# A graph kernel's expert stage: histogram, places and one-hot transposes moved ahead, exponentials of three blocks asked for sooner, gathers paced by 26.5 experts

## The edit

`due` asks for the exponentials of blocks 3, 4 and 5 ahead of passes 21, 25 and 27; before, blocks 3 and 4 were taken ahead of 22 and 27 and block 5 behind all passes. The 64 histogram batches go in three bunches instead of five, ahead of blocks 0, 1 and 2. The places are made ahead of block 3 instead of block 5, and TensorE and ScalarE transpose `hot` between half passes from number 43 on, in the banks of the histogram, instead of behind all passes. The wait that holds the gathers to the experts' progress counts 398 units over 648 columns instead of 420.

```diff
-    due = (7, 12, 17, 22, 27)
-    halves = [(0, 12)] + [(2 * n + 3, 2 * n + 9) for n in due[:4]]
-    asked = [(0, 16), (16, 28), (28, 40), (40, 52), (52, HIST_BATCHES), (HIST_BATCHES, HIST_BATCHES), (HIST_BATCHES, HIST_BATCHES)]
+    due = (7, 12, 17, 21, 25, 27)
+    PACED_UNITS = (GROUPS * EXPERTS - 1) * (2 * HC + GT) - (2 * HC + GT) // 2
+    halves = [(0, 12)] + [(2 * n + 3, 2 * n + 9) for n in due[:2]]
+    asked = [(0, 28), (28, 46), (46, HIST_BATCHES)]
+    PLACES = len(asked)
+    COUNTED = 2 * due[2] + 4
+    TURNED = COUNTED + 5
...
+        lane_ps = (psC[:, :], number_ps[:, :])
+
+        def batches_at(n):
+            return range(2 * (n - TURNED), min(2 * (n - TURNED) + 2, BATCHES)) if n >= TURNED else range(0)
...
-                    n, u = divmod(k * GROUPS * EXPERTS * EXPERT_UNITS // W_LOW - LEAD, EXPERT_UNITS)
+                    n, u = divmod(k * PACED_UNITS // W_LOW - LEAD, EXPERT_UNITS)
...
-                    for k in range(*asked[j]):
-                        ones(k)
-                    if j == len(due):
+                    if j < PLACES:
+                        for k in range(*asked[j]):
+                            ones(k)
+                    if j == PLACES:
                         places()
...
+                def total():
+                    pe.wait_ge(s_one, HIST_BATCHES + 1)
+                    nc.tensor.matmul(psC[:, 0:TILES], upto[:], counts[:, 0:TILES], start=True, stop=True)
+                    nc.tensor.matmul(psC[:, TILES:HIGHS], c.ones[:], counts[:, 0:TILES], start=True, stop=True).then_inc(s_sums, 1)
+
+                def turned_hot(b):
+                    if b == 0:
+                        pe.wait_ge(s_hot, 1)
+                    if b >= 2:
+                        pe.wait_ge(s_hotT, b - 1)
+                    for t in range(4 * b, min(4 * b + 4, TILES)):
+                        last = nc.tensor.transpose(lane_ps[b % 2][:, t % 4 * P:(t % 4 + 1) * P], hot[:, t, :], c.ident[:])
+                    last.then_inc(s_hotp, 1)
...
+                            if n == COUNTED:
+                                total()
+                            for b in batches_at(n):
+                                turned_hot(b)
...
+                def turned_hot(b):
+                    act.wait_ge(s_hotp, b + 1)
+                    n = min(4, TILES - 4 * b)
+                    nc.scalar.copy(hot[:, 4 * b:4 * b + n, :].rearrange("p t l -> p (t l)"), lane_ps[b % 2][:, 0:n * P]).then_inc(s_hotT, 1)
...
+                    for b in batches_at(2 * n):
+                        turned_hot(b)
...
+                    for b in batches_at(2 * n + 1):
+                        turned_hot(b)
...
-                for b in range(BATCHES):
-                    act.wait_ge(s_hotp, b + 1)
-                    n = min(4, TILES - 4 * b)
-                    nc.scalar.copy(hot[:, 4 * b:4 * b + n, :].rearrange("p t l -> p (t l)"), fill[b % 2][:, 0:n * P]).then_inc(s_hotT, 1)
```

More of the change, by code:

```diff
@@ L1721, in gat_gather_experts @@
         psC = ps("hi_ps", [P, 512])
-        numbers = ps("hi_numbers", [P, 512])[:, 0:P]
+        number_ps = ps("hi_numbers", [P, 512])
+        numbers = number_ps[:, 0:P]
+        lane_ps = (psC[:, :], number_ps[:, :])
+        def batches_at(n):
+            return range(2 * (n - TURNED), min(2 * (n - TURNED) + 2, BATCHES)) if n >= TURNED else range(0)
         s_blank, s_blankst = c.sem("gg_blank"), c.sem("gg_blankst")
@@ L2073, in expert @@
                                              bias=b1[:, e * HC + i % HC:e * HC + i % HC + 1]).then_inc(s_ge, 1)
-                    if not (isinstance(g, int) and n == 0):
+                    for b in batches_at(2 * n):
+                        turned_hot(b)
+                    if n:
                         act.wait_ge(s_yst, 16 * n)
```

## The program it belongs to

```python
h = (x_flat @ W_gat).reshape(M, HEADS, NUM_EXPERTS)
src = jnp.concatenate([edge_index[0], loops])
dst = jnp.concatenate([edge_index[1], loops])
a_src = (h * att_src).sum(-1)
a_dst = (h * att_dst).sum(-1)
e = jax.nn.leaky_relu(a_src[src] + a_dst[dst], negative_slope=0.2)
e_max = jax.ops.segment_max(e, dst, num_segments=M)
ee = jnp.exp(e - e_max[dst])
denom = jax.ops.segment_sum(ee, dst, num_segments=M)
alpha = ee / (denom[dst] + 1e-16)
agg = jax.ops.segment_sum(h[src] * alpha[:, :, None], dst, num_segments=M).reshape(M, -1) + b_gat
scores = _layernorm(agg, ln_gamma, ln_beta).reshape(M, HEADS, NUM_EXPERTS).mean(1)
topk_s, topk_i = jax.lax.top_k(scores.reshape(Bc, Nc, NUM_EXPERTS), TOP_K)
w = jax.nn.softmax(topk_s, axis=-1)
for ei in range(NUM_EXPERTS):
    g = jnp.where(topk_i == ei, w, 0.0).sum(-1)
    hh = jax.nn.gelu(x @ W1[ei] + b1[ei], approximate=False)
    out = out + g[..., None] * (hh @ W2[ei] + b2[ei])
```

## Baseline

| | us |
|---|---|
| median of 3 runs | 2302.93 (2301.63 to 2309.6) |
| profiled execution, its own time | 2302.97 |
| its span | 2301.1 |
| first product of the experts (PE L2009) | at 1297.67 |
| a one-hot batch on VectorE (L1945 + L1946, mean) | 2.286 + 1.781 |
| transposes of `hot` (PE L2059) | from 2068.84 for 9.71 |
| first gather of the combining stage (POOL L2186) | at 2145.01 |
| rows moved from 2050 to 2100 us | 191 GB/s |

### One profiled run, no edit

The page is one execution under the profiler, slowest core; times in us unless marked ns, Lnnn a source line. Parts: engine busy times, 40 slices in busy tenths (PEclk is TensorE's granted clock), DMA queues, the critical chain, the costliest instruction groups (busy, mean ns, idle before and its releaser), DMA issues. The chain is left out here.

```text
span 2301.1 us, 26715 instructions
## 1 busy us (share of the span) xinstructions
PE 1812.9 (79%) x7528; PEld 1278.1 (56%) x7528; DVE 1197.6 (52%) x2204; ACT 887.4 (39%) x1904; POOL 1495.5 (65%) x1512
## 2 busy tenths in 40 slices
PE   4699999977778777875656799999999999931435
PEld 3565555655556555554436576677677766620423
DVE  6464333356556555552449534345454564372588
ACT  2443555545444544543315322322323232221134
POOL 2277777767677776776750476777777777777530
PEclk8899999999889899887875799999999999965555
DMA  5544333354544545445338822132322223252564
GB/s 178 167 145 156 101 99 102 105 160 126 159 128 126 159 131 157 126 147 172 102 87 277 298 54 62 42 83 58 82 58 66 59 67 75 42 174 57 175 195 160
DMA packets 197051, 282.87 MB, mean 123 GB/s; under 512 B 43023, under 2 KB 147443, under 8 KB 195762
## 3 DMA queue, kind: packets, MB, share of 16 engines
q0 software_dynamic: 61280, 115.13, 19.6%
q1 hardware_dynamic: 97218, 121.11, 16.0%
q10 hardware_dynamic: 38416, 44.96, 5.9%
HBM read 195.29 MB, written 85.80 MB: 122 GB/s over the span
## 5 line engine op out<-in xcount | busy, mean ns | idle before, releaser
L864 POOL DMA_INDIRECT ag_msg<-xn_tab,step_src x784 | 791.7, 1010 | 298.5 <-issue 239.6
L1831 POOL DMA_INDIRECT edge_rows<-hx_d,gat_src x648 | 628.7, 970 | 209.2 <-issue 201.3
L1132 PE MATMUL ag_ps<-ag_msg,ag_hot 128*128 x1760 | 497.7, 432 | 193.7 <-POOLq L850 178.3
L1132 PEld LDWEIGHTS ag_ps<-ag_msg,ag_hot 128*128 128x128 f32 x1760 | 361.8, 214 | 328.0 <-issue 273.3
L886 DVE TENSOR_TENSOR acc<-acc,ag_ps 128x257 f32 x440 | 186.1, 423 | 494.9 <-PE ag_ps L1132 474.4
L2009 PE MATMUL ex_ps<-co_rows 128*128 128x448 f32 x896 | 347.7, 546 | 28.3 <-ACT co_rows L2072 15.8
L1311 ACT ACTIVATE gat_self<-iota_row,step_nloc 128x128 f32<-128x128 f32 x880 | 269.1, 388 | 242.9 <-PE ag_ps L1132 175.9
L2024 PE MATMUL ex_ps<-co_rows 128*128 128x256 f32 x1568 | 344.2, 380 | 0.0
L2024 PEld LDWEIGHTS ex_ps<-co_rows 128*128 128x128 f32 x1568 | 296.5, 190 | 42.8 <-issue 3.5
L1945 DVE TENSOR_TENSOR hi_one_low<-hi_numbers,hi_low 128x2048 bf16<-128x2048 f32 x64 | 146.3, 2286 | 274.6 <-PE hi_ps L2032 274.5
L2009 PEld LDWEIGHTS ex_ps<-co_rows 128*128 128x128 f32 x896 | 170.6, 192 | 188.2 <-issue 169.9
(11 more groups left out here) (384 smaller groups left out, 1979.0 us busy)
## 6 DMA issues: line engine op xcount, KB each, us to landing
y_d<-co_rows ACTq DMA_DIRECT2D x28, 896.0 KB, 4.2
co_rows<-y_d SPq DMA_DIRECT2D x28, 896.0 KB, 10.9
ag_msg<-xn_tab,step_src POOLq DMA_INDIRECT x784, 2.8
xnT<-base_d SPq DMA_DIRECT2D x7, 1792.0 KB, 10.8
edge_rows<-hx_d,gat_src POOLq DMA_INDIRECT x648
base_d<-xnT ACTq DMA_DIRECT2D x7, 1024.0 KB, 6.4
sums_d<-edge_rows SPq DMA_DIRECT2D x5, 1344.0 KB, 5.3
xg<-in_x_dram SPq DMA_DIRECT2D x7, 896.0 KB, 6.0
```

What stands on the lines that cost most here:

```text
L864: pool.indirect_dma_start(msg[:, b % RING, u, 0:D], None, c.xn_tab, bass.IndirectOffsetOnAxis(ap=t.idx[:, at:at + 1], axis=0)).then_inc(s_ ...
L1132: last = nc.tensor.matmul(bank[(at + r) % BANKS][:, 0:ROWW], hot[:, k, v0 + r * JOIN + j, :], ring[:, j * ROWW:SLOTS * ROWW][:, ds(places[ ...
L1831: pool.indirect_dma_start(G[:, j % RING, w, :], None, c.hx_d, bass.IndirectOffsetOnAxis(ap=plan.idx[:, at + w:at + w + 1], axis=0)).then_i ...
```

## Forecast, written ahead of the run

The prediction took GpSimd's gathers to set the pace where the change acts. Gain 0 from the shortened tail, and late row loads ending the stage near 2165 instead of 2144 us (+20), gave 2323 us, range 2301 to 2335.

## On the chip

Run time went up by 1.0%.

The changed kernel took 2331.00 us (median of 10 runs, 2319.03 to 2340.47) against 2304.61 us before (10 runs, 2301.63 to 2309.92): a ratio of 1.0101, with a 95% interval of 1.0078 to 1.0123. By that ratio it is slower by about 23 us; the two medians lie 26 us apart. The profiled execution has a span of 2326.1 us.

What follows compares the result with a forecast made beforehand.

Steps and rivals of the forecast that it cites:

- the forecast cause: ScalarE, SyncE: exponentials asked for sooner delay expert 27's store and the row loads behind it; stage end +20 us.
- histogram batches in bursts of three: TensorE: bursts of three batches hold it some 3 us each, beside gathers, so off the path.
- The gathers don't move: GpSimd: 648 gathers, 1290.3 to 2127.0 us, set the pace with almost no wait on experts; looser pace buys nothing.
- The sooner exponentials: ScalarE: expert 25 waits for block 4, 27 for block 5 (2091.1); expert 27 stores at 2113 instead of 2043.
- The loads ahead of the last stores: SyncE: ten loads, 9.2 MB, start near 2117, move 48 us at 191 GB/s to 2165; last two stores stand behind.
- the forecast chain: Late exponentials, late expert 27 store, late row loads, last stores behind them: stage ends near 2165 instead of 2144, +20 us.
- The rival that was named: SyncE: two stores overtake the loads' data, only the issue counts (2139.5), time stays 2304 us; chance of same 0.27.
- Moving places and transposes gains nothing: Tail: places, one-hots and 49 transposes (2031 to 2079 us) ran beside gathers, off the path; taking them out gains 0.

## Afterwards

### Why the prediction was right in time, and where its chain was wrong

**Forecast: 2323 us, slower by 20.** Measured: 2331.00 us at the median, a ratio of 1.0101, which is 23 us. Direction and size came out, but by luck. The largest cause was priced at nothing, the forecast cause at more than twice its worth, and the two errors cancelled.

**The main cause: histogram batches in bursts of three.** Beside the expert passes TensorE multiplies batches of one-hots, which VectorE writes, into a histogram; the change hands it up to three batches behind one half pass (one of the two layers of an expert). The prediction saw the bursts (some 3 us of TensorE's time each) and priced them at 0, as work beside gathers that set the pace. That step failed. VectorE writes one-hots into two buffers and takes 4.07 us for a batch, so the third batch behind a half pass makes TensorE wait 3.36 us. The waits came to 56.7 us, 17 in number; expert 24 stored at 2050.5 instead of 1948.3 us, and the last expert, 27, at 2131.2 instead of 2043.1. With the same batches spread so that no more than two came at once, and nothing else changed, TensorE waited 2.0 us for one-hots, the last gather started at 2126.5 and the time fell from a ratio of 1.0101 to 1.0036 of the kernel before: two thirds of the loss. With the bursts kept and the exponentials back at their old places the ratio was 1.0101 again (four runs, 1.0051 to 1.0150): the bursts alone are enough for most of the loss, by this ratio for all of it.

**How the bursts reach the end: on two ways at once.** GpSimd's gathers are held to the experts' progress; with the experts that late, the hold took effect, and the last gather started at 2144.2 instead of 2127.0 us. And SyncE loads rows for the next stage only when the last expert is stored, so these loads began at 2135.5 instead of 2047.4 us. The first way alone is not the loss: with the hold taken out and the bursts kept, the last gather started at 2133.9 us, the first load at 2127.1, and the kernel still took 2322.10 us, a ratio of 1.0082 (1.0059 to 1.0105). Nor is the second: with the bursts kept and the exponentials at their old places, the stage ended 4.5 us behind the issue of the last store, as before, so the loads no longer held the stores; they only put off the landing of the last block by some 3.6 us. But the last gather started 850.0 us behind the first one instead of 836.7, and the loss stayed. How much of the loss goes either way when both are late, the runs don't separate.

**"The gathers don't move", from their rate in the kernel before.** That they were bound by GpSimd there was read rightly: 648 gathers in 837 us, with 26 releases by the experts, none after more than 0.3 us. It was no evidence that they would stay so. The hold on them had slack only as long as the experts kept their time, and the change took that time from them. In the changed kernel 36 releases came from the experts, after 29.0 us.

**The sooner exponentials.** ScalarE takes the exponentials of a block of gathered rows between two expert passes, and the change asks for those of blocks 4 and 5 sooner, ahead of passes 25 and 27. The prediction had pass 25 wait for block 4 until 2020 us, pass 27 for block 5 until 2091, and expert 27 store at 2113. In the changed kernel the first wait did not occur, since the bursts had made pass 25 later than block 4, and the second was 8.8 us. With the bursts removed the chain ran as forecast: waits of 41.4 and 22.4 us, block 5's exponentials at 2091.9, store of expert 27 at 2114.1. So the mechanism was right and hidden behind the larger delay. With both causes undone the ratio was 1.0008 (0.9984 to 1.0032). The sooner exponentials account for the 0.36% that the spread batches left, some 8 us; on top of the bursts they cost nothing that the runs resolve.

**The loads ahead of the last stores.** SyncE issues ten loads of rows for the next stage, and behind them the last two stores of sums. These loads were to hold the stage's end, by 48 us from their start at 191 GB/s. They do hold it, but for less: the stage ended 33.7 us behind the first load in the changed kernel, 34.3 with the batches spread, 33.7 without the hold on the gathers. The rate was mis-sized: 191 GB/s was a mean over 2050 to 2100 us of the kernel before, and in parts of that stretch the loads were already through. By narrower windows of the same trace they ran at 332 GB/s from 2057 to 2077 us, and 19 GB/s moved in the ten us behind:

```profile
2057.00:2067.00 10.00, 0.00 (x0) 0.00 (x0) 9.39 (x6) 0.00 (x0) 7.56 (x9) 0.50 1.11 332
2067.00:2077.00 10.00, 8.11 (x41) 6.22 (x42) 2.15 (x3) 5.35 (x10) 7.56 (x9) 0.65 1.11 332
2077.00:2087.00 10.00, 1.52 (x9) 0.86 (x9) 1.61 (x6) 3.13 (x5) 7.62 (x8) 0.69 0.11 19
```

With the batches spread it was 340 and 356 GB/s from 2128 to 2148 us:

```profile
2128.00:2138.00 10.00, 0.00 (x0) 0.00 (x0) 4.55 (x18) 1.14 (x3) 0.00 (x0) 0.50 1.10 340
2138.00:2148.00 10.00, 0.00 (x0) 0.00 (x0) 4.40 (x21) 3.40 (x4) 0.00 (x0) 0.50 1.10 356
2148.00:2153.00 5.00, 0.00 (x0) 0.00 (x0) 0.15 (x1) 0.34 (x1) 0.17 (x1) 0.50 0.37 146
```

(The columns are the window, its length, the busy times of PE, PEld, DVE, ACT and POOL, then granted clock, DMA share and GB/s; from 2128 us on TensorE is idle and the DMA engines are full.) So the forecast chain alone was worth 8 us by the measured ratio, not 20. The missing part was made good by the bursts.

**How the late loads delay the end.** The next stage began some 25 us later than before. Of these, 17.2 are the later start of the last gather, and 7.7 came behind it: the stage ended 25.0 us behind that start (2169.2 - 2144.2), before 17.3 (2144.3 - 2127.0). Of the 7.7 us, 3.4 lie in the landing of the last block: VectorE began on it 5.8 us behind the last gather's start (2150.0), before 2.4 (2129.4). That is the loads' traffic: with the batches spread it was 5.9 us, and 2.5 when the loads started only behind the landing. The rest lies in the last stores: issued by 2160.5, they let the stage end 8.8 us later; before it was 4.5 (2139.8 to 2144.3). SyncE waited 8.2 us for them to land, before 2.8. The transfers of the loads were running meanwhile. The Trainium skill, "DMA: Bandwidth & Descriptors", section "Queues, rings and completion order", says that a DMA engine takes the descriptors of one ring in order, though a later one may finish its write before an earlier one; stores of the same issuing engine then stand behind its loads, with which these 8.8 us agree. That it is the order in the ring, and not only the traffic, is not shown: with the stores put ahead of the loads, the loads kept SyncE issuing for 21.1 us and ended the stage at 2164.0 by that.

**The rival that was named** (the stores overtake the loads' data, 2304 us) did not come about: wherever the loads started at 2118 us or later, the stage ended late. From its first gather's start to its end it took 854.0 us before, 878.2 in the changed kernel, 860.0 with the batches spread, 867.8 without the hold on the gathers, 870.9 with the exponentials back at their old places, and 852.0 with both causes undone, where the loads started at 2043.6.

**"Moving places and transposes gains nothing"** held within the interval: with the bursts and the sooner exponentials undone, and the places and transposes left where the change puts them, the ratio was 1.0008 (0.9984 to 1.0032).

### What to carry to other kernels

When a producer and a consumer share two buffers, and filling one takes longer than using it (here 4.07 us against some 0.8), work handed over in threes makes the consumer wait once per handful, however low the mean rate: count the largest burst, not the average. A wait that costs nothing in a trace is not thereby harmless; ask how much slack it has, and which part of the change eats it. A delay can reach the end on several ways at once, so that taking out one of them gives little back. A transfer rate for a sum is read from windows that hold nothing but the transfer.

### What the runs showed of the hardware

TensorE's granted clock fell behind the short waits. After a histogram batch of two, a wait of 3.36 us and 16 more small products, the clock was 0.51 from 1397 to 1401 us, the lower of its two levels (1.2 GHz of 2.4), and 1.00 from 1401 to 1410. Of the 17 waits 13 have a layer of 14.0 to 14.5 us behind them instead of 12.3, and two more one of 13.1 and 13.3: together some 27 us on top of the 56.7 us of waiting, the larger part of what remains of expert 24's 102 us. With the batches spread the clock was 1.00 from 1397 to 1410 us, and the layer at 1415.6 took 12.26 us. The Trainium skill, "TensorE: Matmul & The Clock Gate", section "HAM oscillation — how this bites in real kernels", describes waits (there for transfers) between groups of products that put the clock down and make the next group start slowly, every time; the trace agrees for 15 of the 17 waits, and behind the other two the layer took 12.26 us.

Issuing is not free for the engine that does it: with the last stores put ahead of them, ten row loads of 896 KB held SyncE's queue for 21 us, from 2142.2 to 2163.3, and the stage could not end before. In the kernel before their issue took 22.5 us (2047.4 to 2069.9).

Gathers land later beside such loads: the last block landed 5.9 us behind the start of its last gather with the loads running, and 2.5 us with the loads behind it (batches spread in both).
